# PSUM banks, adapter loads and weight halves moved in a fused attention and linear kernel

## The diff under test

The attended product goes round six banks instead of three, and the spread row minimum of a pair goes to bank 0 (bank 4 for the first pair). The linear layer goes round all eight banks. The adapter's loads (A) are issued at the very start for the first image and two units earlier for the second; what used them stays where it was, as B. The high and the low half of each weight tile (F) and its store (G) stand one unit later than the adding of the adapter (W). In the preparation, Q0 and Q1 come a unit earlier, and the first exponentials stand at Q3 instead of Q2.

```diff
--- before.py
+++ after.py
@@ -76,16 +76,17 @@
 
 
     steps = {name: [] for name in ("start", "f", "u0", "u1")}
-    steps["start"] = "X0 X1 X2 Y0 X3 Y1 X4 Y2".split()
-    steps["u0"] = {0: "X5 Y3", 1: "Y4", 2: "S0 Y5", 3: "H0 S1 X6", 4: "L8 L9 X7 Y6 A0 S2", 5: "Y7 H1", 6: "L10 L11 W0 H2", 7: "W1 X8",
-                   8: "W2 X9 Y8", 9: "W3 Y9 S3", 10: "W4 H3", 11: "W5 X10", 12: "W6 X11 Y10 S4", 13: "W7 Y11 H4 L12 L13", 14: "S5",
-                   15: "H5 L14 L15 Z0", 16: "X12", 17: "X13 Y12", 18: "Y13", 19: "X14 S6", 20: "X15 Y14", 21: "Y15 H6", 22: "S7", 23: "H7"}
-    steps["u1"] = {4: "X6", 5: "X7 Y6 A0", 6: "W0 Y7", 7: "W1 S3 X8", 8: "W2 H3 X9 Y8 L10 L11", 9: "W3 Y9", 10: "W4 S4 X10", 11: "W5 H4 X11 Y10",
-                   12: "W6 Y11 L12 L13", 13: "W7 S5", 14: "H5", 15: "L14 L15 Z0", 16: "X12", 17: "X13 Y12", 18: "Y13 S6", 19: "X14", 20: "X15 Y14",
-                   21: "Y15 H6", 22: "S7", 23: "H7"}
+    steps["start"] = "A0 X0 X1 X2 Y0 X3 Y1 X4 Y2".split()
+    steps["u0"] = {0: "X5 Y3", 1: "Y4", 2: "S0 Y5", 3: "H0 S1 X6", 4: "L8 L9 X7 Y6 B0 S2", 5: "Y7 H1", 6: "L10 L11 W0 H2", 7: "F0 W1 X8",
+                   8: "F1 W2 X9 Y8 G0", 9: "F2 W3 Y9 S3 G1", 10: "F3 W4 H3 G2", 11: "F4 W5 X10 G3", 12: "F5 W6 X11 Y10 S4 G4",
+                   13: "F6 W7 Y11 H4 L12 L13 G5", 14: "F7 S5 G6", 15: "H5 L14 L15 G7", 16: "X12", 17: "X13 Y12", 18: "Y13", 19: "X14 S6",
+                   20: "X15 Y14", 21: "Y15 H6", 22: "S7", 23: "H7"}
+    steps["u1"] = {3: "A0", 4: "X6", 5: "X7 Y6 B0", 6: "W0 Y7", 7: "F0 W1 S3 X8", 8: "F1 W2 H3 X9 Y8 L10 L11 G0", 9: "F2 W3 Y9 G1",
+                   10: "F3 W4 S4 X10 G2", 11: "F4 W5 H4 X11 Y10 G3", 12: "F5 W6 Y11 L12 L13 G4", 13: "F6 W7 S5 G5", 14: "F7 H5 G6",
+                   15: "L14 L15 G7", 16: "X12", 17: "X13 Y12", 18: "Y13 S6", 19: "X14", 20: "X15 Y14", 21: "Y15 H6", 22: "S7", 23: "H7"}
     steps["f"] = {3: "L0 L1 L2 L3", 4: "X0", 5: "X1 Y0", 6: "X2 Y1", 7: "X3 Y2 S0", 8: "Y3 H0", 9: "S1 L4 L5", 10: "X4 H1", 11: "X5 Y4 L6 L7",
                   12: "Y5", 13: "S2", 14: "H2", 15: "L8 L9"}
-    prepare = {29: "Q0", 30: "Q1", 31: "Q2", 33: "Q3", 36: "Q4", 37: "Q5", 38: "Q6"}
+    prepare = {28: "Q0", 29: "Q1", 31: "Q2", 33: "Q3", 36: "Q4", 37: "Q5", 38: "Q6"}
 
     def named(text):
         return [(one[0], int(one[1:])) for one in text.split()]
@@ -259,7 +260,10 @@
             return banks[:, n * BANK:(n + count) * BANK]
 
         def pv_bank(n):
-            return bank(5 + n % (7 * NP) % 3)
+            return bank((5, 6, 7, 4, 1, 2)[n % (7 * NP) % 6])
+
+        def mb_bank(pp):
+            return bank(0 if pp % NP else 4)
 
         def left_factor(n):
 
@@ -267,7 +271,7 @@
             return s1(pp) if k == 5 else a_block(pp, k in (3, 4), k in (2, 4, 6))
 
         def f_bank(g, c):
-            return 4 + 2 * (g % 2) + c
+            return 2 * (g % 4) + c
 
         x_dma = [sem(f"x_dma{n}") for n in range(8)]
         xt_dma = [sem(f"xt_dma{n}") for n in range(4)]
@@ -427,6 +431,9 @@
             def load_adapter(b):
                 if b:
                     sp.wait_ge(f_ps, 2 * NT)
+                else:
+                    for a in range(NA):
+                        sp.dma_start(b_raw[:, :, a * R:(a + 1) * R], lora_b[a].rearrange("(t p) r -> p t r", p=P)).then_inc(b_dma, DMA)
                 sp.dma_start(a_mat(b), lora_a.rearrange("a r d -> (a r) d")).then_inc(a_dma, DMA)
 
             def load_weight(b, w):
@@ -527,8 +534,10 @@
                     load_x(b, n)
                 if kind == "Y":
                     turn_x(b, n)
-                if kind == "Z":
-                    store_split(b, NK - 1)
+                if kind == "A":
+                    load_adapter(b)
+                if kind == "G":
+                    store_split(b, n)
 
             for t in range(8):
                 load_x(0, t)
@@ -540,16 +549,10 @@
                     if kind == "U":
                         store_unit(b, n)
                         store_turned(b, n - 1)
-                    if kind == "A":
-                        if b == 0:
-                            for a in range(NA):
-                                sp.dma_start(b_raw[:, :, a * R:(a + 1) * R], lora_b[a].rearrange("(t p) r -> p t r", p=P)).then_inc(b_dma, DMA)
-                        load_adapter(b)
+                    if kind == "B":
                         load_weight(b, 0)
                         load_weight(b, 1)
                     if kind == "W":
-                        if n:
-                            store_split(b, n - 1)
                         if b == 0:
                             sp.wait_ge(wf_done, n + 1)
                             sp.dma_start(wf_mem[n], w_turned[n % 2]).then_inc(wf_dma[n % 2], DMA)
@@ -613,6 +616,8 @@
                 pe.wait_ge(xt_dma[j % 4], 2 * DMA * uses(b * NT + j, 4))
                 if ub >= 3:
                     pe.wait_ge(e_kept, ub - 2)
+                if b and u == 0:
+                    pe.wait_ge(y_evac, 2 * NT - 4)
                 lhs, rhs = xt(b, j), xt(b, 4 * c, 4)
                 for k in range(NK):
                     mm = product(bank(ub % 3)[:, 0:n * P], [lhs[:, 0, s, k, :] for s in range(2)],
@@ -665,7 +670,7 @@
                     pe.wait_ge(wf_done, NK)
                 for i in range(2):
                     t = 2 * (pp % NP) + i
-                    tr = nc.tensor.transpose(bank(4)[:, i * P:(i + 1) * P], rmin[:, t:t + 1].to_broadcast([P, P]), ident[:, :])
+                    tr = nc.tensor.transpose(mb_bank(pp)[:, i * P:(i + 1) * P], rmin[:, t:t + 1].to_broadcast([P, P]), ident[:, :])
                 tr.then_inc(mb_ps, 1)
 
             def attend(pp, k):
@@ -679,8 +684,8 @@
                         pe.wait_ge(y_evac, 2 * NT)
                 pe.wait_ge(h_done, n + 1)
                 pe.wait_ge(l_done, n + 1)
-                if pp % NP or k >= 3:
-                    before, kb = (n - 3) // 7, (n - 3) % 7
+                if pp % NP or k >= 6:
+                    before, kb = (n - 6) // 7, (n - 6) % 7
                     if kb:
                         pe.wait_ge(evac_dve, 7 * before + (kb, 6, 7)[max(kb - 4, 0)])
                     else:
@@ -698,11 +703,10 @@
                     pe.wait_ge(wld_dma[0], DMA * (b + 1))
                     pe.wait_ge(wld_dma[1], DMA * (b + 1))
                     pe.wait_ge(mb_done, NP * (b + 1))
-                    pe.wait_ge(evac_dve, 7 * NP * (b + 1) - 1)
-                elif t == 1:
-                    pe.wait_ge(evac_dve, 7 * NP * (b + 1))
+                if t < 4:
+                    pe.wait_ge(evac_dve, 7 * NP * (b + 1) - (4, 3, 1, 0)[t])
                 else:
-                    pe.wait_ge(y_evac, 2 * g - 2)
+                    pe.wait_ge(y_evac, 2 * g - 6)
                 left, wt = f_turned(b, t), w_all(b)
                 for c in range(2):
                     for k in range(NK):
@@ -1049,7 +1053,7 @@
                 if pp:
                     act.wait_ge(sub_first, pp)
                     act.wait_ge(sub_second, pp)
-                nc.scalar.activation(mb[:, :, :].rearrange("p i n -> p (i n)"), bank(4)[:, 0:2 * P], ACT.Copy).then_inc(mb_done, 1)
+                nc.scalar.activation(mb[:, :, :].rearrange("p i n -> p (i n)"), mb_bank(pp)[:, 0:2 * P], ACT.Copy).then_inc(mb_done, 1)
 
             def exponentials(pp, i):
                 act.wait_ge((sub_first, sub_second)[i], pp + 1)
@@ -1125,6 +1129,7 @@
                                 act.wait_ge(wf_dma[n % 2], DMA * (n // 2))
                                 act.wait_ge(we_done, n - 1)
                             nc.scalar.activation(w_turned[n % 2], bank(4, 2), ACT.Copy, scale=WS).then_inc(wf_done, 1)
+                    if kind == "F":
                         act.wait_ge(we_done, b * NK + n + 1)
                         if b or n >= 2:
                             act.wait_ge(wst_dma[n % 2], DMA * (4 * b + n // 2))
@@ -1132,6 +1137,7 @@
                     if kind == "Q":
                         if n == 2:
                             copy_row_min(b * NP)
+                        if n == 3:
                             exponentials(b * NP, 0)
                             exponentials(b * NP, 1)
                         if n >= 4:
@@ -1282,7 +1288,7 @@
             for b in range(NB):
                 for kind, n in order[b]:
                     step(b, kind, n)
-                    if kind == "W":
+                    if kind == "F":
                         pool.wait_ge(wh_done, b * NK + n + 1)
                         nc.gpsimd.tensor_tensor(w_split(b, n)[:, 1, :], w_eff[n % 2], w_split(b, n)[:, 0, :], ALU.subtract).then_inc(wlow_done, 1)
                     if kind == "Q":
```

## What the kernel has to compute

```python
def _L0_attn_ref(x, gamma):
    energy = jnp.einsum('bit,bjt->bij', x, x)
    energy_new = jnp.max(energy, axis=-1, keepdims=True) - energy
    attention = jax.nn.softmax(energy_new, axis=-1)
    out = jnp.einsum('bij,bjt->bit', attention, x)
    return gamma * out + x

def _L0_ffn_ref(x, weight, bias, lora_A, lora_B, lora_start_indices):
    y = jnp.einsum('bsd,od->bso', x, weight) + bias
    B = x.shape[0]
    seg = jnp.searchsorted(lora_start_indices, jnp.arange(B), side='right') - 1
    adapter_idx = jnp.clip(seg - 1, 0, lora_A.shape[0] - 1)
    A = lora_A[adapter_idx]
    Bw = lora_B[adapter_idx]
    lo = jnp.einsum('bsr,bor->bso', jnp.einsum('bsd,brd->bsr', x, A), Bw) * LORA_SCALE
    use_lora = (seg > 0)[:, None, None]
    return y + jnp.where(use_lora, lo, jnp.zeros((), dtype=y.dtype))
x = L0_attn_x                                   # (2, 2048, 1024), float32
x = x + _layernorm(_L0_attn_ref(_layernorm(x, axis=-1), L0_attn_gamma), axis=-1)
x = x + _layernorm(_L0_ffn_ref(_layernorm(x, axis=-1), L0_ffn_weight, L0_ffn_bias, L0_ffn_lora_A, L0_ffn_lora_B, L0_ffn_lora_start_indices), axis=-1)
```

## Baseline

| what | value |
|---|---|
| median of 3 runs | 1553.36 us |
| the profiled execution's own time | 1557.6 us |
| its span | 1555.8 us |
| TensorE busy | 1385.7 us (89%) |
| VectorE, ScalarE, GpSimd busy | 870.9, 524.6, 703.5 us |
| mean granted TensorE clock | 0.959 |

### One profiled run, no edit

The page is one execution under the profiler, slowest core; times in us unless marked ns, Lnnn a source line. Parts: engine busy times, 40 slices in busy tenths (PEclk is TensorE's granted clock), DMA queues, the critical chain, the costliest instruction groups (busy, mean ns, idle before and its releaser), DMA issues.

```text
span 1555.8 us, 18159 instructions
## 1 busy us (share of the span) xinstructions
PE 1385.7 (89%) x6880; PEld 668.6 (43%) x6880; DVE 870.9 (56%) x1220; ACT 524.6 (34%) x532; POOL 703.5 (45%) x696
## 2 busy tenths in 40 slices
PE   5597999998888989898896889999988898879997
PEld 3464455443433334343354444454443343334443
DVE  5654523577777765454534444236777777754432
ACT  4343312433333342253422332124433333223331
POOL 6456503455555551347444544124555555413333
PEclk9798999999999999999997899999999999999999
DMA  7686534544334437687726765445444443566563
GB/s 211 185 256 205 149 120 166 164 152 158 124 130 156 153 133 215 161 211 188 183 104 162 188 191 126 143 130 168 162 153 145 162 130 127 177 189 146 154 160 96
DMA packets 287543, 250.31 MB, mean 161 GB/s; under 512 B 145280, under 2 KB 248704, under 8 KB 282848
## 3 DMA queue, kind: packets, MB, share of 16 engines
q1 hardware_dynamic: 287456, 249.15, 54.5%
HBM read 135.86 MB, written 79.69 MB: 139 GB/s over the span
## 4 chain that ended last, share of the span: by engine, by line
PE 20%; DVE 10%; POOL 9%; ACT 5%; issue 4%; DMA 3%; SPq 1%; ACTq 0%; POOLq 0%; DVEq 0%
PE banks L608 19%; DVE bn L741 3%; ACT smem L1081 2%; POOL xmem L1241 1%; DVE xmem L868 1%; DVE coef L863 1%; DVE smem L878 1%; POOL xmem L1247 1%; POOL xmem L1240 1%; DVE xmem L832 1%; DVE xmem L827 1%; ACT xmem L1056 1%; ACT xmem L1069 1%; ACT smem L1006 1%; POOL a_r L1188 1%
## 5 line engine op out<-in xcount | busy, mean ns | idle before, releaser
L608 PE MATMUL banks<-vmem,xmem 128*128 128x512 f16 x2688 | 597.8, 383 | 54.2 <-DVE xmem L856 24.7
L608 PE MATMUL banks<-xmem 128*128 128x512 f16 (+4 forms) x2400 | 432.8, 342 | 33.0 <-DMA xmem<-vmem 16.1
L608 PEld LDWEIGHTS banks<-vmem,xmem 128*128 128x128 f16 x2688 | 262.8, 99 | 383.3 <-issue 74.3
L608 PE MATMUL banks<-xmem,vmem 128*128 128x512 f16 x1440 | 321.3, 386 | 21.4 <-DMA vmem<-vmem 12.0
L608 PEld LDWEIGHTS banks<-xmem 128*128 128x128 f16 (+1 forms) x2400 | 222.0, 103 | 222.3 <-issue 35.0
L832 DVE TENSOR_TENSOR xmem<-xmem 128x1024 f16<-128x1024 f32 x112 | 158.0, 1411 | 140.8 <-ACT xmem L1069 140.8
L608 PEld LDWEIGHTS banks<-xmem,vmem 128*128 128x128 f16 x1440 | 142.3, 99 | 200.3 <-issue 23.1
L1069 ACT ACTIVATE xmem<-xmem 128x1024 f16<-128x1024 f32 x112 | 116.1, 1047 | 171.4 <-POOL xmem L1247 112.2
L1056 ACT ACTIVATE xmem<-xmem,ln 128x2048 f32<-128x2048 f32 x32 | 63.9, 1996 | 217.4 <-DVE xmem L827 212.7
L1231 POOL TENSOR_TENSOR xmem<-xmem,mb 128x2048 f32<-128x2048 f32 x16 | 78.2, 4888 | 100.9 <-DMA xmem<-e_mem 86.6
L888 DVE TENSOR_TENSOR vmem<-vmem 128x1024 f16<-128x1024 f32 x30 | 37.2, 1238 | 154.8 <-ACT vmem L1104 154.7
(11 more groups left out here) (105 smaller groups left out, 1333.4 us busy)
## 6 DMA issues: line engine op xcount, KB each, us to landing
xmem<-e_mem SPq DMA_DIRECT2D x32, 1024.0 KB, 8.1
smem<-e_mem SPq DMA_DIRECT2D x32, 1024.0 KB, 6.0
smem<-in_L_attn_x SPq DMA_DIRECT2D x60, 512.0 KB, 5.1
e_mem<-smem SPq DMA_DIRECT2D x104, 256.0 KB, 2.7
x_mem<-smem SPq DMA_DIRECT2D x32, 512.0 KB, 2.9
out_x<-vmem SPq DMA_DIRECT2D x32, 512.0 KB, 4.9
vmem<-x_mem SPq DMA_DIRECT2D x30, 512.0 KB, 4.1
xmem<-w_mem SPq DMA_DIRECT2D x4, 2048.0 KB, 9.6
```

The lines of the kernel that those rows point to most:

```text
L608: mm = nc.tensor.matmul(ps, left[u], right_[v], start=first and n == 0, stop=last and n == 2)
```

## On the chip

New time over old: 1.0043, so close to no change.

The changed kernel takes 1560.57 us, the median of 6 runs (1557.51 to 1564.75), and the kernel before 1553.74 us beside it (1551.76 to 1557.61). The ratio is 1.0043, with a 95% interval of 1.0023 to 1.0063: slower by 0.43%, where 1529 us were forecast.

The account below looks back on a forecast made before the run. TensorE, busy for 89% of the span, was taken to bound the kernel wherever it doesn't stand still. Gains of 7 + 8 + 5 + 4 = 24 us took 1553.4 us to 1529 us, range 1513 to 1546.

Parts of the forecast that it names:

- Six banks in the attended product: Attended product, both images: six banks remove TensorE's waits of 25.4 + 22.2 us, but these are slack; 0 us gained.
- Eight banks in the linear layer: First image's linear layer: TensorE's 8.7 us of waits for L902 go, turned inputs being ready in time; 7 us gained.
- The adapter's waits of 18.9 and 10.3 us: TensorE's waits for adapter loads, first and second image: both go, but only 8 us and 5 us are gained.
- The halves a unit later: Weight-tile halves, both images: waits leave the queues of ScalarE and GpSimd; 4 us gained together, less sure than the rest.
- The way to the slower side: Start and energies: adapter packets delay first transposes, SyncE issues loads and transposes late; 1560 us, chance of slower 0.04.
- the 20 us counted for the adapter and the linear layer: Gains forecast: 8 us and 5 us from adapter waits in the two images, 7 us from the first image's linear layer.

## Review

### Why the prediction was wrong

**Main cause.** The stores of the weight halves, moved to the end of a unit in SyncE's queue, are issued behind transposes and row loads; ScalarE needs the place they free, and waits, and TensorE waits 26.2 us in two for what stands behind ScalarE. The late halves and stores alone, put on the kernel before, took 1574.6 us against 1555.98 us, 18.6 us more. Without them the rest of the change took 1540.64 us against 1555.18 us, and the whole change with its stores put at the front of their unit 1535.1 us. ScalarE's waits for these stores before it writes a high half are 3.1 us before, 48.1 us in the change and 18.7 us with the stores ahead.

The steps, one by one:

- *Six banks in the attended product were counted as 0 us although TensorE waited 47.6 us for two evacuations: right.* The pair takes 42.53 us, before 42.56 us. The chain of waits from one softmax sum to the next has no TensorE in it, so a wait for a bank became a wait for a low half, 40.6 us of them. The banks of both stages alone gave a ratio of 0.9992 (0.9979 to 1.0005).
- *Eight banks in the linear layer, counted as 7 us: wrong.* I said that the turned inputs are ready in time. They are not: in the first image's linear layer TensorE waited 8.7 us for evacuations and 5.5 us for a turned input, and now waits 13.4 us in four for turned inputs. The stage got 1.2 us shorter, from 188.9 to 187.7 us; with only the banks changed it took 189.4 us. The wait for the stage's first turned input, ahead of its first matmul, grew too, from 0.7 to 4.6 us. VectorE makes the low half from which an input is turned only behind the evacuation that it does late, so the same delay reaches TensorE by another way.
- *The adapter's waits of 18.9 and 10.3 us, counted as 13 us of gain: wrong.* Early adapter loads alone gave 1556.77 us against 1555.98 us. In the first image new waits of 6.3 and 7.3 us stand in place of the 18.9 us, and the loads at the start put off the first matmul from 15.5 to 19.4 us; by 121 us TensorE is 1.0 us behind the kernel before. SyncE's queue shows what puts off the first matmul: in the change, the loads of the small rows of the adapter, three issues, held it for 8.17 us at the start, where they took 1.87 us in their old place in the kernel before. In the second image the wait for the adapter is still 9.7 us, because what came last was not the load. ScalarE copies the turned adapter behind a row tile that waits for GpSimd, 6.0 us, and only then can VectorE finish.
- *The halves a unit later, counted as 4 us of gain: wrong in sign, and the step that decided.* I looked at the waits that this takes out of ScalarE and GpSimd and not at what ScalarE itself waits for, the store of the tile two before. The term that I gave as a gain of 4 us measured 18.6 us of loss. What the term says of the halves themselves fits the runs: with the stores ahead in their unit, the kernel with late halves took 1535.1 us, 5.5 us less than with the halves back in their old unit. The store's new place was left out.
- *The way to the slower side was half right.* It named the start, which does come 4.1 us late, and SyncE's queue, and 1560 us. But it had loads and transposes wait behind stores; it is the stores that wait behind them. That its 1560 us is the measured time is luck: the loads at the start cost nothing that can be told, and gains of the preparation that it didn't know stand against the loss.
- *The preparation, a unit earlier, was not in the sum at all.* By the rows it is worth some 10 us. With the exponentials of the first pair one step later and its strips loaded a unit earlier, ScalarE no longer stands before the copy of a turned unit. TensorE's rows there, in the kernel with only the adapter loads early (the first fence) and in the change with halves and stores back (the second), are:

```profile
247.40 0.63 PE L628 MATMUL banks<-ident,smem 128*128 128x128 f32 x4 [3.05 <-ACT smem L1042]
247.87 7.03 PE L606 MATMUL banks<-xmem 128*128 128x512 f16 x24
254.73 0.60 PE L628 MATMUL banks<-ident,smem 128*128 128x128 f32 x4
255.17 5.34 PE L606 MATMUL banks<-xmem 128*128 128x512 f16 x24
```

```profile
243.74 0.60 PE L630 MATMUL banks<-ident,smem 128*128 128x128 f32 x4
244.17 5.34 PE L606 MATMUL banks<-xmem 128*128 128x512 f16 x24
249.35 0.60 PE L630 MATMUL banks<-ident,smem 128*128 128x128 f32 x4
```

The wait is 3.05 us, and the 24 matmuls behind it take 7.03 us instead of 5.34: 4.7 us in this image. In the second image the wait at the same place is 3.6 us and the 24 matmuls take 7.60 us, 5.9 us together. All four kernels with the old preparation have these two waits, each of 3 to 4 us, and none of the four with the new one has them. No run changed the preparation alone, so its price is from these rows and by subtraction. The parts that were run alone add up to 18.6 - 1.4 + 0.8 = 18.0 us and the change as a whole to 6.8 us; the 11.2 us between are the preparation and whatever the parts do to each other. Two other subtractions give 13.9 us (the change with halves and stores back against banks and adapter loads alone) and 11.8 us (the change without its early adapter loads, against late halves and banks alone).

The change with the late halves and stores undone, 1540.64 us, would have been inside the stated range of 1513 to 1546 us, but not by the working: the 20 us counted for the adapter and the linear layer measured about nothing, and the preparation, which wasn't counted, makes the gain.

What was not tried: the store of tile 5 moved by itself, and the stores' landing time with less other traffic. So how much of the 18.6 us is the later issue and how much the slower landing is open.

### What to carry to other kernels

When an operation is put later in its queue, look up who waits for the buffer that it, or the transfer behind it, frees, and put the transfer at the place in the issuing queue where its data is ready, ahead of issues that wait for something else. Here that place alone was worth some 25 us (1560.57 and 1535.1 us). A large total of waits on the busiest engine is no price: ask which chain would set the next wait, and follow it through every engine; here taking out 47.6 us of waits for banks and 18.9 us for a load gained nothing, while two waits of 3 to 4 us behind ScalarE's exponentials, which the sum had not looked at, count for more, by the rows and by subtraction, than both.

### What the runs showed of the hardware

The stores of weight halves, 512 KB each, also took longer from issue to landing in the kernel after. In the kernel before (the first fence) and in the kernel after (the second), smallest, median and largest in us:

```profile
DMA to landing us min/median/max: 3.1/3.5/7.9
```

```profile
DMA to landing us min/median/max: 3.0/5.6/7.9
```

In the change they go out right behind transposes and row loads of the same queue, and tile 5's in the first image took 7.2 us until ScalarE could go on. With the stores at the front of their unit the median was 4.2 us. The Trainium skill says in "DMA: Bandwidth & Descriptors", section "Queues, rings and completion order", that on each DMA engine the descriptors of a queue are consumed in ring order, which fits these rows; no run here separates that from a shortage of bandwidth.

In the kernel after, ScalarE did nothing from 138.97 to 150.79 us, and GpSimd's row sums, which need no store, stood behind the low half of the same tile in its queue all the while. The Trainium skill has the same in "PSUM — Partial Sum Buffer", section "Engine vs sequencer instructions": the queues of ScalarE, VectorE and GpSimd are strictly first in, first out. This case's trace agrees, with 11.82 us.

A short wait of TensorE can cost more than itself, and need not. In the kernel with only the adapter loads early, 24 matmuls took 7.03 us instead of 5.34 after 3.05 us of standing still; the mean granted clock of the 3.2 us from 247.8 us was 0.53, near the lower of its two levels (1.2 GHz, where full speed is 2.4 GHz). With only the banks changed, TensorE waited 3.86 us at the same place of the second image, and the 24 matmuls behind it took 5.34 us at a granted clock of 1.00. Over the first 200 us, with the long waits, the mean granted clock was 0.88 in the change and 0.92 before.
